# A two-layer graph attention kernel: the first layer's start, row statistics, compares and si transfers rearranged

**Trace summary.** One profiled execution on the slowest core, in us unless ns is written; L12 is line 12 of the kernel. 1 busy time (PEld: TensorE's weight loads), 2 busy tenths in 40 slices (PEclk: granted clock), 3 DMA queues, 4 the chain that ended last, 5 costly groups with the idle time before them and its releaser, 6 DMA issues.

```text
span 659.7 us, 22103 instructions
## 1 busy us (share of the span) xinstructions
PE 580.4 (88%) x9440; PEld 500.6 (76%) x9440; DVE 591.8 (90%) x1027; ACT 471.7 (72%) x502; POOL 58.9 (9%) x107
## 2 busy tenths in 40 slices
PE   1769999999959949999988999988999988999940
PEld 1736666666636629999988999988989988999940
DVE  5898988888858568899999999999989999999997
ACT  3452222222214669999999999999999999999743
POOL 0001333322223330000000000000000000000000
PEclk9999999999989978999999999999999999999985
DMA  8992799999994003020020030020040030030004
GB/s 285 376 408 113 261 413 409 411 411 409 411 331 171 13 15 66 3 67 3 3 67 2 3 67 3 2 67 3 2 67 3 3 66 3 3 115 3 2 2 144
DMA packets 44121, 85.83 MB, mean 130 GB/s; under 512 B 3456, under 2 KB 25088, under 8 KB 44032
## 3 DMA queue, kind: packets, MB, share of 16 engines
q1 hardware_dynamic: 38704, 82.13, 34.9%
q10 hardware_dynamic: 5328, 2.36, 1.3%
HBM read 80.22 MB, written 4.26 MB: 128 GB/s over the span
## 4 chain that ended last, share of the span: by engine, by line
PE 42%; DVE 28%; DMA 14%; issue 12%; DVEq 3%; ACT 0%; ACTq 0%
PE ps L634 28%; DMA arena<-in_adj 13%; PE ps L581 12%; DVE arena L799 6%; DVE arena L809 6%; DVE arena L963 2%; DVE mask L687 2%; DMA mask<-in_b_fc 1%; DVE arena L926 1%; DVE arena L942 1%; DVE arena L905 1%; DVE stats L1013 1%; DVEq L1033 1%; PE ps L551 1%; DVE arena L914 1%
## 5 line engine op out<-in xcount | busy, mean ns | idle before, releaser
L634 PE MATMUL ps<-arena 128*128 128x99 bf16 x8192 | 371.4, 208 | 17.3 <-DVE arena L809 9.3
L634 PEld LDWEIGHTS ps<-arena 128*128 128x128 fp8e4 x8192 | 368.3, 97 | 20.5 <-issue 20.1
L394 ACT ACTIVATE arena<-arena,sj 128x2048 int8<-128x2048 f32 x192 | 366.8, 1990 | 4.3 <-PE ps L634 4.2
L581 PE MATMUL ps<-arena,mask 128*128 128x388 bf16 x1024 | 179.6, 329 | 5.4 <-DVE arena L780 2.8
L581 PEld LDWEIGHTS ps<-arena,mask 128*128 128x128 fp8e4 x1024 | 99.8, 98 | 70.0 <-issue 7.9
L809 DVE SCALAR_TENSOR_TENSOR arena<-arena,mask 128x2048 uint32<-128x2048 uint32 x64 | 146.2, 2285 | 4.0 <-ACT arena L394 4.0
L687 DVE TENSOR_SCALAR mask<-arena 128x1024 int8<-128x1024 int32 x108 | 76.5, 711 | 17.5 <-DMA arena<-in_adj 16.8
L963 DVE TENSOR_SCALAR arena<-arena 128x2048 uint32<-128x2048 uint32 x64 | 78.1, 1221 | 2.1 <-PE ps L634 2.1
L405 ACT ACTIVATE arena<-arena,mv 128x128 f32<-128x128 f32 x32 | 12.9, 402 | 92.3 <-DVE mv L833 92.2
L799 DVE TENSOR_SCALAR arena<-arena 128x2048 int8<-128x2048 f32 x62 | 78.7, 1270 | 0.0
L926 DVE TENSOR_REDUCE arena<-ps 128x132 f32<-128x396 f32 x64 | 34.1, 566 | 3.6 <-PE ps L634 1.0
(11 more groups left out here) (116 smaller groups left out, 339.4 us busy)
## 6 DMA issues: line engine op xcount, KB each, us to landing
arena<-in_adj SPq DMA_DIRECT2D x108, 512.0 KB, 9.6
mask<-in_adj SPq DMA_DIRECT2D x5, 2048.0 KB, 22.1
arena<-si_rows SPq DMA_DIRECT2D x8, 1024.0 KB, 9.2
hfeat<-in_x SPq DMA_DIRECT2D x4, 512.0 KB, 5.8
x_rows<-arena ACTq DMA_DIRECT2D x32, 64.0 KB, 5.6
arena<-x_rows SPq DMA_DIRECT2D x5, 256.0 KB, 5.4
out_rows<-arena SPq DMA_DIRECT2D x5, 256.0 KB, 2.0
late<-x_rows SPq DMA_DIRECT2D x3, 256.0 KB, 3.4
```

The source lines that it names most:

```text
L394: act.activation(slots[g % SLOTS][:, :, j, :].bitcast(I8), sib[c].rearrange("p (t i) -> p t i", t=HT), ACT.Sign, bias=bias).then_inc(signs, 1)
L581: ins = pe.matmul(acc[s][:, 0:G_COLS], mask[:, t, j, :].bitcast(FP8), G[:, j, :], start=(j == 0), stop=(j == T - 1))
L634: ins = pe.matmul(ps[:, BANKS * k + b, at:at + 3 * HW], slots[g % SLOTS][:, i, j, :].bitcast(FP8), V[:, g * GT + j, k, :], start=(g == 0 a ...
```

**Starting point.**

| | us |
|---|---|
| median of 3 runs (lowest, highest) | 664.06 (663.27, 665.32) |
| the profiled execution: its own time | 661.57 |
| the profiled execution: span | 659.7 |
| busy in the span: TensorE | 580.4 (88%) |
| busy in the span: VectorE | 591.8 (90%) |
| busy in the span: ScalarE | 471.7 (72%) |

**Reference program.**

```python
def L0(X, A, W_fc, b_fc, w_att, b_att):              # N = 4096, d = 128
    H = X @ W_fc + b_fc
    scores = (H @ w_att[:d])[:, None] + (H @ w_att[d:])[None, :] + b_att
    scores = jnp.where(A > 0, scores, -1e9)
    return jax.nn.softmax(scores, axis=1) @ H

def L1(x, adj, W, a, gamma, beta):                   # 4 heads of 32
    h = (x @ W).reshape(N, 4, 32)
    si, sj = h @ a[:32, 0], h @ a[32:, 0]
    e = leaky_relu(si[:, None] + sj[None], 0.2)      # per head
    attn = softmax(where(adj > 0, e, -9e15))
    out = (attn @ h).reshape(N, 128)
    return gamma * (out - mean) * rsqrt(var + 1e-5) + beta

h = relu(layernorm(x)); x = x + L0(h, adj, ...)
h = relu(layernorm(x)); x = x + L1(h, adj, ...)
```

**Change tried.** Rows 0 and 1 of the first layer run side by side, quarter by quarter of G (`first_rows`). Six of the eight products that sum H for its mean are put between the pieces of the first product, two stay behind the maximum; the exponentials are written straight into H's last column. The row's sum comes from the instruction that forms x1, in place of two statistics instructions and their drains on VectorE; ScalarE centres D times the row, squares it with a sum and takes the root, and VectorE's reciprocal (`row_scale`) moves into the next row's step. The compares run at most one row tile further ahead than the fixed lead and get there later. The si store comes after the loads of row tile 24 in place of 27, its load after those of tile 26 in place of 28, with two tile loads between the two; the last row's step is reordered.

```diff
+        junk = one.take(D, BF16, 2)
-        e_w = tail.take(T, F32, 4)
-        nsj_begun, inverse1 = w_aug[:, 0:2], w_aug[:, 2:4]
+        nsj_begun, inverse1, sum1, square1 = [w_aug[:, 2 * n:2 * n + 2] for n in range(4)]
...
-            for t in range(1 + RAW_TILES, T - 4):
+            for t in range(1 + RAW_TILES, T - 7):
                 load_tile(t)
...
             store_si(0)
-            load_tile(T - 4)
+            for t in range(T - 7, T - 5):
+                load_tile(t)
             sp.wait_ge(si_out, 16)
             load_si(0, 0)
-            for t in range(T - 3, T):
+            for t in range(T - 5, T):
                 load_tile(t)
...
-            act.activation(e_w, Hbuf[:, :, D], ACT.Exp, bias=mv[:, 3:4]).then_inc(e0, 1)
+            act.activation(Hbuf[:, :, D], Hbuf[:, :, D], ACT.Exp, bias=mv[:, 3:4]).then_inc(e0, 1)
...
-                act.wait_ge(var1, m + 1)
-                act.activation(hn[:, s], x1[:, s], ACT.Identity, bias=mv[:, 2:3], scale=-1.0).then_inc(hn1, 1)
-                act.activation(mv[:, 6:7], mv[:, 3:4], ACT.Sqrt, bias=eps[:, :]).then_inc(sd1, 1)
+                act.wait_ge(x1_set, m + 1)
+                act.activation(hn[:, s], x1[:, s], ACT.Identity, bias=sum1[:, s:s + 1], scale=-float(D)).then_inc(hn1, 1)
+
+            def square(m, s):
+
+                act.wait_ge(hn1, m + 1)
+                act.activation(junk, hn[:, s], ACT.Square, accum_out=square1[:, s:s + 1]).then_inc(square_set, 1)
+
+            def deviation(m):
+
+                act.wait_ge(square_set, m + 1)
+                act.activation(mv[:, 6:7], square1[:, m % 2:m % 2 + 1], ACT.Sqrt, bias=eps[:, :], scale=1.0 / D ** 3).then_inc(sd1, 1)
...
                 if m:
                     store_x1(m - 1, (m - 1) % 2)
+                square(m, m % 2)
+                deviation(m)
+                if m:
                     features(m - 1, (m - 1) % 2)
...
-                act.activation(hT[:, s], psT[s][:, 0:D], ACT.Relu, scale=-1.0).then_inc(hT1, 1)
+                act.activation(hT[:, s], psT[s][:, 0:D], ACT.Relu, scale=-1.0 / D).then_inc(hT1, 1)
...
+            def last_features():
+
+                m, s = T - 1, 1
+                act.wait_ge(feat_ps, m + 1)
+                act.wait_ge(scale1, m + 1)
+                r = inverse1[:, s:s + 1]
+                act.activation(sj[:, m, :], psF[s][:, D + H:D + 2 * H], ACT.Copy, scale=r).then_inc(sj_set, 1)
+                act.activation(si[:, m, :], psF[s][:, D:D + H], ACT.Copy, scale=r)
+                act.activation(hfeat[:, m, :, 0:HD], psF[s][:, 0:D].rearrange("p (h w) -> p h w", h=H), ACT.Copy, scale=r).then_inc(feat, 1)
+
+            begun = {T - 6: ((0, 0),), T - 5: ((0, 1),), T - 4: ((0, 2), (1, 0)), T - 3: ((1, 1),), T - 2: ((1, 2),)}
+            for m in range(T - 1):
                 tile_step(m)
-                if m == T // 2 + 3:
+                if m == T // 2 + 2:
                     si_to_sbuf(0)
-                if m == T - 7:
+                if m == T - 6:
                     act.wait_ge(sib_in[0], 16)
                     act.wait_ge(compared, QUARTERS * (T - 1 - RAW_TILES))
-                if T - 7 <= m < T - 1:
-                    sign(0, 0, (m - (T - 7)) // 3, (m - (T - 7)) % 3)
+                for g, j in begun.get(m, ()):
+                    sign(0, 0, g, j)
+            relu(T - 2, 0)
+            features(T - 2, 0)
+            store_x1(T - 2, 0)
+            centre(T - 1, 1)
+            square(T - 1, 1)
             relu(T - 1, 1)
-            features(T - 1, 1)
+            deviation(T - 1)
+            last_features()
             store_x1(T - 1, 1)
...
                     ins.then_inc(hp0, 1)
-            pe.wait_ge(ones_set, 2)
+                    if k:
+                        mean_of(2 * k + half - 2)
...
-            for m in range(2 * PIECES):
-                mean_of(m)
+            for half in range(2):
+                mean_of(2 * PIECES - 2 + half)
...
+            def first_rows():
+
+                for q in range(QUARTERS):
+                    pe.wait_ge(g_ready, q + 1)
+                    for t in range(2):
+                        pe.wait_ge(raw_compared if t else compared, q + 1)
+                        pe.nop(nofuse=True)
+                        for j in range(q * T // QUARTERS, (q + 1) * T // QUARTERS):
+                            ins = pe.matmul(acc[t][:, 0:G_COLS], mask[:, t, j, :].bitcast(FP8), G[:, j, :],
+                                            start=(j == 0), stop=(j == T - 1))
+                        if q == QUARTERS - 1:
+                            ins.then_inc(rows_done, 1)
...
-            rows(0, {})
-            rows(1, {})
+            first_rows()
...
-                if t == T // 2 + 4:
+                if t == T // 2 + 3:
                     at[28] = lambda: turn_si(0)
...
-                    dve.tensor_copy(g[:, :, D:W0], e)
-                    dve.tensor_tensor(g[:, :, 0:D], g[:, :, 0:D], e.to_broadcast([P, 8, D]), ALU.mult).then_inc(g_f32, 1)
+                    dve.tensor_tensor(g[:, :, 0:D], g[:, :, 0:D], g[:, :, D:W0].to_broadcast([P, 8, D]), ALU.mult).then_inc(g_f32, 1)
...
                 between(0)
+                if m:
+                    row_scale(m - 1)
                 dve.wait_ge(rows_done, m + 1)
...
-                dve.scalar_tensor_tensor(x1[:, s], num[:, 0:D], mv[:, 1:2], x_all[:, m], ALU.mult, ALU.add)
-                dve.drain()
-                dve.bn_stats(stats[:, 0, :], x1[:, s])
-                dve.drain()
-                dve.bn_aggr(mv[:, 2:4], stats[:, 0, :]).then_inc(var1, 1)
+                dve.scalar_tensor_tensor(x1[:, s], num[:, 0:D], mv[:, 1:2], x_all[:, m], ALU.mult, ALU.add,
+                                         accum_out=sum1[:, s:s + 1]).then_inc(x1_set, 1)
                 between(3)
+
+            def row_scale(m):
+
+                s = m % 2
                 dve.wait_ge(sd1, m + 1)
                 if m >= 2:
                     dve.wait_ge(feat, m - 1)
...
-            upto = [0] + [min(len(compares), QUARTERS * (m + 1) + max(0, m - 2) // 2) for m in range(T)]
+            upto = [0] + [min(len(compares), QUARTERS * (m + 1) + min(max(0, m - 4) // 4, QUARTERS)) for m in range(T)]
...
+            row_scale(T - 1)
             mask_pass(0, 0, 1)
 
             dve.wait_ge(h_ones, T)
-            dve.wait_ge(feat, T)
+            dve.wait_ge(feat, T - 1)
+            dve.wait_ge(sj_set, 1)
...
             dve.wait_ge(mx1_ps, 2)
+            dve.wait_ge(feat, T)
```

More of the change, by code:

```diff
@@ L186, in build @@
         x1_plus, num_set = sem("x1_plus"), sem("num_set")
-        var1, sd1, hn1, t1, hT1 = sem("var1"), sem("sd1"), sem("hn1"), sem("t1"), sem("hT1")
-        feat_ps, feat, scale1 = sem("feat_ps"), sem("feat"), sem("scale1")
+        x1_set, sd1, hn1, t1, hT1 = sem("x1_set"), sem("sd1"), sem("hn1"), sem("t1"), sem("hT1")
+        feat_ps, feat, scale1, square_set = sem("feat_ps"), sem("feat"), sem("scale1"), sem("square_set")
+        sj_set = sem("sj_set")
         si_ps, si_sb, si_out = sem("si_ps"), sem("si_sb"), sem("si_out")
@@ L314, in add_beta @@
             def add_beta(m, s):
-                pool.wait_ge(var1, m + 1)
+                pool.wait_ge(x1_set, m + 1)
                 pool.tensor_tensor(x1_beta[:, s], x1[:, s], beta_b[:, :], ALU.add).then_inc(x1_plus, 1)
@@ L435, in features @@
                 act.activation(hfeat[:, m, :, 0:HD], psF[s][:, 0:D].rearrange("p (h w) -> p h w", h=H), ACT.Copy, scale=r).then_inc(feat, 1)
-            for m in range(T):
+            def last_features():
[8 more added lines that the diff above has]
+            for m in range(T - 1):
                 tile_step(m)
-                if m == T // 2 + 3:
+                if m == T // 2 + 2:
                     si_to_sbuf(0)
-                if m == T - 7:
+                if m == T - 6:
                     act.wait_ge(sib_in[0], 16)
                     act.wait_ge(compared, QUARTERS * (T - 1 - RAW_TILES))
-                if T - 7 <= m < T - 1:
-                    sign(0, 0, (m - (T - 7)) // 3, (m - (T - 7)) % 3)
+                for g, j in begun.get(m, ()):
[5 more added lines that the diff above has]
+            square(T - 1, 1)
             relu(T - 1, 1)
-            features(T - 1, 1)
+            deviation(T - 1)
+            last_features()
             store_x1(T - 1, 1)
@@ L542, in _ @@
             pe.wait_ge(waug, 1)
+            pe.wait_ge(ones_set, 2)
             for k in range(PIECES):
@@ L564, in _ @@
             pe.matmul(psM[:, 8:8 + 2 * H], wt_1, cols, start=True, stop=True).then_inc(w1aug_ps, 1)
+            def first_rows():
[9 more added lines that the diff above has]
+                            ins.then_inc(rows_done, 1)
             def rows(t, at):
                 s = t % 2
-                if t >= 2:
-                    pe.wait_ge(rows_read, t - 1)
+                pe.wait_ge(rows_read, t - 1)
                 for j in range(T):
@@ L573, in rows @@
                         q = j // (T // QUARTERS)
```

(10 more changed lines are left out.)

**After the run.** Run time went down by 1.6%.

The changed kernel takes 653.66 us (median of 6 runs, 652.69 to 655.11), the kernel before in the same comparison 664.35 us (6 runs): ratio 0.9843, 95% interval 0.9823 to 0.9862, that is 10.7 us by the medians. The two profiled executions, 661.57 and 652.69 us, differ by 8.9 us, so the traces account for that much.

A forecast was written before the change was run, and what follows sets the result against it. TensorE was taken to set the first layer's pace, so its stops counted: 8.4 us for the stall and about 2 at the start, about 10.4, less 1.4, gave 664.06 - 9 = 655 us, range 650 to 660.5.

The forecast's parts named there:

- TensorE's stall of 6.7 us and the slow matmuls behind it: First layer, about row 26: TensorE's 6.71 us wait and 16 matmuls at 4.49 instead of 2.80 us go, 8.4 us saved.
- The si load was issued late: Queue of loads, first layer: it waited 4.3 us for the si store to land, so the adjacency behind came late.
- Less lead of the compares: Strongest way to slower: later loads, 0.5 us waiting in some 26 rows, 13 us, about 667 us; slower given 0.07.
- Moving six of the eight mean products ahead: Start, before G: G gains by not waiting for them, the pieces lose it again; counted as zero.
- Running the first two rows side by side: Start of the first layer: row 1 in the gaps of row 0's waits for G hides about 2 us.
- The shorter statistics: VectorE, first layer: off the path in steady rows, and in the tail the scale waits behind the ReLU; zero.
- sum of 10.4 us: Whole kernel: the predicted gain of about 10.4 us before the allowance for new waits.
- gave 1.4 us back: Allowance off the gain: si load still shares the queue with the adjacency, compares have less lead; 1.4 us.

**Why the prediction was right, and where not.**

The main cause of the gain is the list that says how far ahead VectorE compares adjacency tiles, together with the later start of the second layer's signs (ScalarE's work for it during the last rows) that the list needs. These two alone took the kernel from 662.86 to 653.57 us (ratio 0.9848), as much as the whole change (0.9843, 664.35 to 653.66 us). With the old list put back into the changed kernel the ratio was 0.9973, nearly all of the gain gone.

*TensorE's stall of 6.7 us and the slow matmuls behind it, 8.4 us, were forecast to go.* They went, and the size held: between the first and the last turn (TensorE's transposition of a row's result x1) the changed kernel is 9.5 us shorter, 0.6 of it by a shorter wait before the last turn. The mechanism was half right. The prediction put the stall first on the queue, which waits 4.3 us between si store and si load, and gave the two tile loads between them and the shorter lead as one cause. The runs part them: with the new order of the si transfers alone the queue waited only 1.2 us, yet the kernel took 662.46 against 663.36 us, VectorE still blocked 5.55 us, and TensorE stopped 3.49 us. The load behind the si load is late in either order: the si load, 1 MB, took 11.4 us to land before and 15.1 us there. What counts is who asks for the late load, and when. The old list makes VectorE, in the step of row 23, compare the first quarter of row tile 29, the very load that stands behind the si load, while TensorE is in row 25. The new list asks for that quarter in the step of row 25. With the list and the signs alone it came no sooner (193.4 us against 192.5), but the wait was 2.79 us in place of 6.44 and did not reach TensorE. VectorE still blocks, 3.66 us in the changed kernel, where the forecast had it no longer block. The rate fits as well: the old list asks for 4.5 quarters of 512 KB in a row of 5.62 us, 420 GB/s, more than the 409 to 411 GB/s that the DMA moved between 86 and 165 us, and VectorE waited 31 times for loads; with the new list alone (at most 396 GB/s) it waited 3 times. The Trainium skill, in the table at the head of "TensorE: Matmul & The Clock Gate", calls VectorE's queue a strict FIFO; the trace agrees, since x1 needed nothing of that load and still stood 6.44 us behind its compare.

*The si load was issued late because the queue waits for the store to land.* The Trainium skill, "DMA: Bandwidth & Descriptors", section "Rules for kernel authors", asks for such a wait when one transfer reads what an earlier one wrote. That wait took the queue 4.3 us before the change and 1.2 us after. It was also 1.2 us with the new order alone, where the stall stayed, so shortening it is not what took the stall away; whether a wait of 4.3 us would do harm beside the new list, no run shows.

*Less lead of the compares was named as the strongest way to slower, 0.5 us in each of 26 rows.* It did not happen: TensorE was busy 167.97 us of the 168 between 60 and 228 us, at full clock. But a shorter lead has a price elsewhere, which the prediction did not see: with the new list and the old start of the signs ScalarE sat 4.59 us in the first sign, waiting for row tile 30 to be compared, TensorE waited 4.02 us for the ReLU behind it, and the kernel gained only 3.6 us (659.77 against 663.36 us).

*Moving six of the eight mean products ahead was counted as zero.* This term was mis-sized. Put between the pieces of the first product, they delay the last piece by 2.4 us; its sum on VectorE, before and after:

```profile
30.80 0.69 DVE L726 TENSOR_TENSOR mask<-ps,mask 128x516 f32<-128x516 f32 x1 [0.42 <-PE ps L551]
33.19 0.70 DVE L768 TENSOR_TENSOR mask<-ps,mask 128x516 f32<-128x516 f32 x1 [1.06 <-PE ps L583]
```

Hence the maximum comes later, and G, the matrix that every row multiplies. TensorE, which had filled the wait for G with these products, sits idle for 7.6 us, after which the granted clock in the first rows is 0.81 in place of 1.00. With all products behind the maximum again the first rows began 2.5 us and the first turn 3.8 us earlier in the trace, and the span was 2.9 us shorter; the timed ratios (0.9827 and 0.9843) overlap, so the price in the time is not settled.

*Running the first two rows side by side was forecast to hide about 2 us.* It does: when the mean products stay where they were, TensorE's waits inside these rows fall from 2.67 us (1.86 and 0.81) to 0.67. The first turn comes 1.96 us earlier (56.20 against 58.16 us). In the change the products take 3.8 us, so its start is 1.9 us slower than before.

*The shorter statistics were counted as zero.* The rows bear that out: VectorE is busy 22.3 us in place of 24.9 between 110 and 140 us, and a row still takes 5.62 us, which TensorE sets. In the last row the wait before the turn is 0.6 us shorter (1.83 us, not 2.43), by the statistics or by the new order of that row's step, which no run parts; what lies behind it, up to the second layer, is 0.3 us longer (11.04 against 10.76 us).

So the sum of 10.4 us held an error of 3.8 us at the start. In the traces 1.4 us of the difference came in the second layer's sweeps, whose code is unchanged; in the eight traces of this case they took 409.9 to 411.9 us, so this is no more than their spread. The forecast gave 1.4 us back for new waits that did not come, which offset part of the error at the start; that the forecast of 655 us lies so near the measured 653.66 is in part luck.

**What to carry to other kernels.**

Where an engine works in order and serves both the path that sets the pace and a prefetch, do not let it consume prefetched data as early as it can: a wait in that order can become a wait of the path, as it did here, so consume just ahead of need, and then look for what had relied on the early consumption. Before moving small matmuls out of a wait into a busy stretch, ask what the wait was hiding: here the first rows began earlier with them in the wait, and TensorE's granted clock stayed at 1.00.

**What the runs showed of the hardware.**

The granted clock answers to a stretch without matmuls, and the bill comes afterwards. In the kernel before, TensorE was idle 2.76 us ahead of its first rows and the clock in them was 1.00, the higher level (2.4 GHz). In the changed kernel it was idle 7.60 us and the first 64 matmuls took 204 ns each at a mean of 0.81; cut in two, the stretch shows 4.5 us at 0.50, the lower level (1.2 GHz), and the rest at 0.99. The same followed the stop of 6.71 us: 16 matmuls took 4.49 us at a mean of 0.62, with 2.80 us in the rows at full clock. The stretches; the first two are of the changed kernel, the last of the kernel before:

```profile
45.10:49.60 4.50, 4.48 (x15) 2.10 (x16) 4.50 (x5) 2.14 (x2) 0.00 (x0) 0.50 1.03 408
49.60:57.90 8.30, 8.30 (x51) 4.88 (x50) 7.06 (x12) 1.06 (x1) 0.00 (x0) 0.99 0.47 185
195.03:199.52 4.49, 4.49 (x19) 2.38 (x18) 3.87 (x13) 0.58 (x4) 1.21 (x3) 0.62 1.04 411
```

Loads were slow behind the si load, 1 MB broadcast over the partitions. It took 11.4 to 15.6 us to land in the eight traces. In the kernel before, the issue of the next load took 4.60 us where the median is 0.33, and the DMA's rate fell from some 410 GB/s to 113 in its lowest microsecond; with the new order alone it was 8.43 us and 87 GB/s. No run here leaves the si load out.
